# Three att buffers, and another order of the att, z and xw tiles on VectorE and ScalarE

**Profiler page.** The page is one execution under the profiler, slowest core; times in us unless marked ns, Lnnn a source line. Parts: engine busy times, 40 slices in busy tenths (PEclk is TensorE's granted clock), DMA queues, the critical chain, the costliest instruction groups (busy, mean ns, idle before and its releaser), DMA issues.

```text
span 1070.4 us, 17375 instructions
## 1 busy us (share of the span) xinstructions
PE 988.4 (92%) x5953; PEld 593.4 (55%) x5953; DVE 777.0 (73%) x2370; ACT 634.4 (59%) x1228; POOL 396.2 (37%) x373
## 2 busy tenths in 40 slices
PE   8897998989899898999989899898989989898997
PEld 5655746456464654646465464645646464563664
DVE  5885685958678596777859677685967769596656
ACT  2775566565666656656665665656566665656423
POOL 0424343333444334344433434333353434334301
PEclk9998999999999999999999999999999999999999
DMA  7010221404123140422414032141312314132111
GB/s 256 1 40 21 60 61 60 119 5 134 42 73 105 60 118 2 121 58 61 118 60 108 11 109 69 61 118 39 100 40 100 79 60 118 29 72 79 28 40 52
DMA packets 87655, 77.31 MB, mean 72 GB/s; under 512 B 64704, under 2 KB 65552, under 8 KB 85776
## 3 DMA queue, kind: packets, MB, share of 16 engines
q1 hardware_dynamic: 86896, 76.04, 24.7%
q10 hardware_dynamic: 672, 0.17, 0.1%
HBM read 43.52 MB, written 16.95 MB: 56 GB/s over the span
## 4 chain that ended last, share of the span: by engine, by line
PE 56%; ACT 14%; DVE 10%; issue 6%; DMA 5%; POOL 2%; ACTq 1%; DVEq 0%; POOLq 0%
PE bank L306 17%; PE bank L308 17%; PE bank L307 17%; ACT att_hi L707 4%; DMA ab_row<-ab_line 4%; ACT bank L696 3%; DVE att L1242 3%; DVE xw_lo L1167 3%; PE bank L538 2%; ACT z_hi L788 2%; POOL att_lo L1659 2%; ACT xw_hi L742 2%; DMA ab_line<-ab_out 1%; PE bank L573 1%; DVE qk L1166 1%
## 5 line engine op out<-in xcount | busy, mean ns | idle before, releaser
L1659 POOL TENSOR_TENSOR att_lo<-att,att_hi 128x512 f16<-128x512 f32 x128 | 148.9, 1164 | 164.0 <-ACT att_hi L707 162.8
L306 PE MATMUL bank<-ht_hi,z_hi 128*128 128x256 f16 x512 | 139.8, 273 | 5.0 <-ACT y L736 5.0
L307 PE MATMUL bank<-ht_lo,z_hi 128*128 128x256 f16 x512 | 139.7, 273 | 0.0
L308 PE MATMUL bank<-ht_hi,z_lo 128*128 128x256 f16 x512 | 139.7, 273 | 0.0
L1358 DVE TENSOR_TENSOR z_lo<-bank,z_hi 128x512 f16<-128x512 f32 x128 | 87.6, 685 | 60.6 <-ACT z_hi L788 60.6
L707 ACT ACTIVATE att_hi<-att 128x512 f16<-128x512 f32 x128 | 80.2, 627 | 81.5 <-DVE att L1242 80.7
L1629 POOL TENSOR_TENSOR att_lo<-h,att_hi 128x512 f16<-128x512 f32 x60 | 74.1, 1257 | 116.3 <-ACT att_hi L834 71.2
L1645 POOL TENSOR_TENSOR x_lo<-x_in,x_hi 128x1024 f16<-128x1024 f32 x28 | 59.1, 2131 | 144.4 <-ACT x_hi L830 144.4
L788 ACT ACTIVATE z_hi<-bank 128x512 f16<-128x512 f32 x128 | 75.2, 588 | 44.3 <-PE bank L308 43.9
L306 PE MATMUL bank<-att_hi,xw_hi 128*128 128x512 f16 x224 | 85.3, 381 | 15.0 <-POOL att_lo L1659 15.0
L1242 DVE SCALAR_TENSOR_TENSOR att<-ab_row,u_col,bank 128x512 f32<-128x512 f32 x120 | 88.9, 741 | 12.0 <-POOL att_lo L1659 7.1
(11 more groups left out here) (216 smaller groups left out, 2506.0 us busy)
## 6 DMA issues: line engine op xcount, KB each, us to landing
x_in<-in_x SPq DMA_DIRECT2D x16, 1024.0 KB, 5.2
out_y<-o SPq DMA_DIRECT2D x30, 512.0 KB, 5.4
ab_row<-ab_line SPq DMA_DIRECT2D x14, 1024.0 KB, 4.7
uv_row<-q_line SPq DMA_DIRECT2D x14, 512.0 KB, 4.3
agg_t<-in_wl SPq DMA_DIRECT2D x4, 256.0 KB, 3.2
y<-in_wg SPq DMA_DIRECT2D x1, 1024.0 KB, 7.8
o<-in_wv SPq DMA_DIRECT2D x1, 1024.0 KB, 9.9
h<-in_woT SPq DMA_DIRECT2D x1, 1024.0 KB, 12.1
```

The costliest lines, as they stand in the source:

```text
L306: pe.matmul(dst, ah, bh, start=(i == 0 and first), stop=False, skip_group_check=skip)
L307: pe.matmul(dst, ah, bl, start=False, stop=False, skip_group_check=skip)
L308: last = pe.matmul(dst, al, bh, start=False, stop=(i == n - 1), skip_group_check=skip)
L1659: pool.tensor_tensor(att_lo[:, n[0], n[1], :], att[:, g % 2, :], att_hi[:, n[0], n[1], :], ALU.subtract).then_inc(s["att_lo_done"], 1)
```

**Starting point.**

| | before |
|---|---|
| median of 3 runs | 1074.2 us (1070.7 to 1075.14) |
| profiled execution, its own time | 1072.15 us |
| its span | 1070.4 us |
| TensorE matmuls busy | 988.4 us (92%) |
| VectorE busy | 777.0 us (73%) |
| ScalarE busy | 634.4 us (59%) |
| GpSimd busy | 396.2 us (37%) |
| DMA, mean | 72 GB/s |

**Reference program.**

```python
# layer 0: attention over the 512 nodes of each graph
q = einsum('c,bcn->bn', wq, x); k = einsum('c,bcn->bn', wk, x)
s = q[:, None, :] + k[:, :, None]
att = softmax(where(s > 0, s, 0.01 * s), axis=-1)
agg = einsum('bcn,bmn->bcm', x, att)
x = layernorm(x + relu(einsum('oc,bcm->bom', adj, agg) + bm[None, :, None]))
# layer 1: two Gram matrices over the 256 rows, masked, normalized and gated
z_l = einsum('bnd,ed->bne', x, W_lang); z_g = einsum('bnd,ed->bne', x, W_grav)
A_l = maximum(cosines of z_l, 0) * not_eye
A_g = exp(-squared distances of z_g / (2 * sigma**2)) * not_eye
K = w_l * rows_normalized(A_l * adj) + (1 - w_l) * rows_normalized(A_g * adj)
x = layernorm(x + einsum('bne,de->bnd', K @ einsum('bnd,ed->bne', x, W_V), W_O))
```

**Patch.** The att tile gets a third buffer, and att tile g waits for att_lo of tile g - 3. VectorE's order becomes att 0, att 1, z_lo 3, z_lo 4, att 2, z_lo 5, att 3, att 4, z_lo 6, att 5, z_lo 7, att 6, xw_lo 0 and 1, att 7, xw_lo 2 to 7. ScalarE's order changes among vb, z_hi, att_hi and xw_hi tiles as the diff shows. The first step of the loop has a small change of the same kind. TensorE's program, the DMAs and the arithmetic are the same.

```diff
-        att = sb("att", [2, N])
+        att = sb("att", [3, N])
 # ScalarE; att_hi_tile reads att[:, g % 3, :]
                 def xw_and_att_hi():
-                    for g in range(5, 8):
-                        if new:
-                            xw_hi_tile(p, 2 * g - 10)
-                            xw_hi_tile(p, 2 * g - 9)
-                        att_hi_tile(q, g)
-                        if g == 5:
-                            vb_tile(q, 7)
+                    att_hi_tile(q, 5)
+                    vb_tile(q, 7)
                     if new:
-                        xw_hi_tile(p, 6)
-                        xw_hi_tile(p, 7)
+                        xw_hi_tile(p, 0)
+                    att_hi_tile(q, 6)
+                    if new:
+                        xw_hi_tile(p, 1)
+                        xw_hi_tile(p, 2)
+                    att_hi_tile(q, 7)
+                    if new:
+                        for k in range(3, 8):
+                            xw_hi_tile(p, k)
 # ScalarE, steady step
                     z_hi_tile(3)
-                    for g in range(5):
-                        att_hi_tile(q, g)
-                        if g != 2:
-                            z_hi_tile(g + 4 if g < 2 else g + 3)
-                        vb_tile(q, g + 2)
+                    att_hi_tile(q, 0)
+                    z_hi_tile(4)
+                    vb_tile(q, 2)
+                    att_hi_tile(q, 1)
+                    z_hi_tile(5)
+                    vb_tile(q, 3)
+                    att_hi_tile(q, 2)
+                    vb_tile(q, 4)
+                    z_hi_tile(6)
+                    att_hi_tile(q, 3)
+                    vb_tile(q, 5)
+                    att_hi_tile(q, 4)
+                    z_hi_tile(7)
+                    vb_tile(q, 6)
                     xw_and_att_hi()
 # VectorE, att_tile
-                wait(dve, s["att_lo_done"], 8 * q + g - 1)
-                dve.scalar_tensor_tensor(out=att[:, g % 2, :], ...)
+                wait(dve, s["att_lo_done"], 8 * q + g - 2 if g > 2 else 8 * q)
+                dve.scalar_tensor_tensor(out=att[:, g % 3, :], ...)
 # VectorE
                 def xw_and_att():
-                    for g in range(5, 8):
-                        if new:
-                            xw_lo_tile(p, 2 * g - 10)
-                            xw_lo_tile(p, 2 * g - 9)
-                        att_tile(q, g)
+                    att_tile(q, 6)
                     if new:
-                        xw_lo_tile(p, 6)
-                        xw_lo_tile(p, 7)
+                        xw_lo_tile(p, 0)
+                        xw_lo_tile(p, 1)
+                    att_tile(q, 7)
+                    if new:
+                        for k in range(2, 8):
+                            xw_lo_tile(p, k)
 # VectorE, steady step
                     att_tile(q, 0)
+                    att_tile(q, 1)
                     z_lo_tile(3)
-                    for g in range(1, 5):
-                        att_tile(q, g)
-                        z_lo_tile(g + 3)
+                    z_lo_tile(4)
+                    att_tile(q, 2)
+                    z_lo_tile(5)
+                    att_tile(q, 3)
+                    att_tile(q, 4)
+                    z_lo_tile(6)
+                    att_tile(q, 5)
+                    z_lo_tile(7)
                     xw_and_att()
```

More of the change, by code:

```diff
@@ L706, in att_hi_tile @@
                 act.wait_ge(s["att_done"], 8 * q + g + 1)
-                act.activation(att_hi[:, g // NC, g % NC, :], att[:, g % 2, :], ACT.Copy)\
+                act.activation(att_hi[:, g // NC, g % NC, :], att[:, g % 3, :], ACT.Copy)\
                    .then_inc(s["att_hi_done"], 1)
@@ L898, in step @@
                         att_hi_tile(1, g)
+                        z_hi_tile(g + 3)
                         vb_tile(1, g + 2)
-                        z_hi_tile(g + 3)
                         if g == 1:
@@ L1240, in att_tile @@
                     dve.wait_ge(s["den_sum_done"], 8 * (q - 1))
-                wait(dve, s["att_lo_done"], 8 * q + g - 1)
-                dve.scalar_tensor_tensor(out=att[:, g % 2, :], in0=a_row[:, j, :], scalar=u_col[:, j, n:n + 1],
+                wait(dve, s["att_lo_done"], 8 * q + g - 2 if g > 2 else 8 * q)
+                dve.scalar_tensor_tensor(out=att[:, g % 3, :], in0=a_row[:, j, :], scalar=u_col[:, j, n:n + 1],
                                          in1=vb_of(q, g), op0=ALU.mult, op1=ALU.max)\
@@ L1494, in step @@
                             constants()
+                    att_tile(1, 5)
                     z_lo_tile(7)
@@ L1658, in step @@
                         n = (g // NC, g % NC)
-                        pool.tensor_tensor(att_lo[:, n[0], n[1], :], att[:, g % 2, :], att_hi[:, n[0], n[1], :],
+                        pool.tensor_tensor(att_lo[:, n[0], n[1], :], att[:, g % 3, :], att_hi[:, n[0], n[1], :],
                                            ALU.subtract).then_inc(s["att_lo_done"], 1)
```

**Estimate beforehand.** TensorE was taken to bound a steady step except in one stretch; 1.69 us plus about 0.8 us gave 2.5 us in 13 steps, 32 us of 1074, hence 1042 us, 8 times in 10 between 1029 and 1058.

**After the run.** New time over old: 0.9576, so faster.

| | before | after |
|---|---|---|
| median | 1074.67 us (4 runs, 1070.7 to 1076.02) | 1028.93 us (4 runs, 1025.82 to 1030.14) |
| ratio after / before | | 0.9576, 95% interval 0.9543 to 0.9609 |
| profiled execution, its span | 1070.4 us | 1023.7 us |
| TensorE matmuls busy | 988.4 us (92%) | 982.8 us (96%) |

The account below looks back on a forecast made before the run.

Parts of the forecast that it names:

- The ring between ScalarE and VectorE: Among xw tiles, att_hi precedes two xw_hi, att follows their two xw_lo; claimed to cause 1.69 and 1.17 us waits a step.
- The wait for the row maxima: TensorE's wait at k_rows, 1.69 us a step; claimed to go away, as k_rows finds its maxima ready.
- The maxima were forecast four microseconds earlier: Row maxima on VectorE: claimed to come near 608.5 instead of 612.28, four microseconds earlier.
- The turn of about 2.6 us: Between ScalarE and VectorE: from att_hi at 607.84 to the end of the next att at 610.32, about 2.6 us.
- About 0.8 us of the 1.17 us for xw_lo goes: TensorE's wait for xw_lo: about 0.8 us of 1.17 us a step goes, xw_lo 3 being done about 1 us earlier.
- The wait for att_lo before agg_product(0) stays: TensorE ahead of agg_product(0): the wait, 1.03 us a step, stays because ScalarE's chain to att_hi 3 is as long.
- The danger that the prediction named, a doubled wait: Before agg_product(0): att_hi 3 behind z_hi 6 doubles the wait, giving about 1082 us; slower by over 0.5% had chance 0.06.
- What follows agg_product(2) moves with TensorE: Later in the step: work behind agg_product(2) moves with TensorE, and the wait for y, 0.39 us a step, with it.
- 2.5 us in each of 13 steps, 32 us: Steady steps that load new xw tiles: 2.5 us saved in each of 13, or 32 us of 1074.
- The other steps give little: Steps other than the 13 steady ones that load new xw tiles: claimed to give little, no figure stated.

**Why the time fell, and why the prediction was right but too small.**

The main cause: VectorE makes att tiles 5 and 6 ahead of the xw tiles and att 7 behind only two of them. Before, ScalarE and VectorE took turns among the xw tiles: three times an att_hi waited for an att that stood behind two xw_lo tiles. From xw_hi 0 to the row maxima this chain took 9.99 us, where TensorE's own work from xw_hi 0 to k_rows, which needs the maxima, takes 7.03 us. TensorE stood still for the difference, with 1.16 us shown for xw_lo and 1.69 us for the maxima in every step. After the change the chain takes 5.77 us, and all but 0.18 us of these stops is gone. With three buffers and VectorE's order changed and ScalarE's left as it was, the kernel took 1023.22 us (ratio 0.9527), no more than with the full change (1028.93 us, 0.9576). With the third buffer and no order changed it took 1066.83 us (0.9935), and with both orders changed and two buffers 1033.92 us (0.9634).

One sum holds for every kernel in which xw_hi 0 starts as soon as TensorE has the first xw product: when k_rows waits for the maxima, TensorE's late starts together are the chain, plus 0.22 us of hand-over, less its own 7.03 us. It is bookkeeping, but it ties the two stops together. A late start is read from start to start; the idle time shown is about 0.16 us less for each.

| kernel | chain | chain + 0.22 - 7.03 | late starts (xw products + k_rows) | idle shown |
|---|---|---|---|---|
| before, att 5 to 7 among the xw tiles | 9.99 us | 3.18 us | 1.32 + 1.85 us | 1.16 + 1.69 us |
| att 6 and 7 among them | 8.58 us | 1.77 us | 0 + 1.77 us | 0 + 1.61 us |
| the same, att_hi 5 and vb 7 ahead of xw_hi 0 | 8.11 us | 1.30 us | 0 + 1.31 us | 0 + 1.14 us |
| VectorE's order alone | 5.86 us | below 0 | 0.27 + 0 us | none |
| the full change | 5.77 us | below 0 | 0.18 + 0 us | none |

In the last two the maxima come early enough, and one xw_lo tile on the way is still a little late.

Point by point:

- **The ring between ScalarE and VectorE is what TensorE waits for, and the change breaks it: right.** The wait for the row maxima was forecast to go, 1.69 us a step, and went, from 23.6 us in all to none. The maxima were forecast four microseconds earlier; the chain to them is 4.2 us shorter. The turn of about 2.6 us is 2.59 us from one att_hi to the next; the two ends that the prediction names, 607.84 and 610.32, are 2.48 us apart.
- **About 0.8 us of the 1.17 us for xw_lo goes: too small.** The start of that xw product was 1.32 us late, and 0.18 us of lateness is left, at the next product. The 0.8 us was reasoned from xw_lo 3 coming about 1 us earlier, and it did, by 0.88 us after xw_hi 0. But the stop was ahead of xw product 6, which waits for xw_lo 2, and xw_lo 2 comes 1.61 us earlier.
- **The wait for att_lo before agg_product(0) stays, as ScalarE's chain up to att_hi 3 is as long as before: wrong.** In undisturbed steps it grew from 0.53 to 0.90 us. z_hi 6 now stands ahead of att_hi 3 on ScalarE; with ScalarE's old order the wait is 0.42 us. The danger that the prediction named, a doubled wait, was real, and cost 0.4 us a step where 1.0 us was feared.
- **What follows agg_product(2) moves with TensorE: right.** The wait for y behind it is 0.37 us in undisturbed steps, before and after, and nothing of the gain was given back later in the step.
- **2.5 us in each of 13 steps, 32 us: a little small.** The undisturbed period fell by 2.67 us. Of late starts 1.32 - 0.18 us went ahead of the xw products and 1.85 us ahead of k_rows, k_rows itself runs 0.05 us shorter, and 0.37 us came back at att_lo. The 13 periods fell by 35.8 us.
- **The other steps give little: this is the step that failed most.** They gave 10.9 us of the 46.7: 6.4 us up to the first steady step and 4.5 us behind the last. Of the 6.4 us, 2.0 us are the attention of the first pair ahead of the loop, whose order is the same and which the third buffer alone speeds up by as much; the prediction put the buffer at nothing. The first step of the loop loses its own wait for the maxima, 1.59 us, and a stretch of 6.1 us at half clock. Behind the last period the wait of 2.65 us in front of the second half of the attention is gone, and 3.4 us at half clock with it. Half of these two stretches, some 5 us, is an estimate of what the clock cost there, and no run ties it to the change, as shown below.

So the main mechanism was right and the sum was short by 13 us; the measured 1028.93 us lie at the very lower end of the range, 1029 to 1058 us. A second estimate, made after the result, was that taking away one of the three turns (att_hi waiting for an att made behind two xw_lo tiles) would be enough, and it failed. With att 5 alone moved ahead of the xw tiles on VectorE, and two turns left, the kernel took 1051.83 us: the turn was worth 1.41 us of chain and not 2.6 us, and TensorE, freed of the stop for xw_lo, arrived at the next one earlier.

The stretch at half clock of the first step, before: busy time of each engine, granted clock (PEclk) and DMA in two windows, the second behind three stops of 2.25, 1.03 and 0.77 us. By the 0.88 of the first window the clock fell ahead of the last of them.

```profile
core 0: us, PE busy (x) PEld busy (x) DVE busy (x) ACT busy (x) POOL busy (x), PEclk, DMA share, GB/s
86.00:89.60 3.60, 1.67 (x12) 1.02 (x12) 2.73 (x5) 3.60 (x8) 2.45 (x3) 0.88 0.01 2
89.60:95.70 6.10, 5.91 (x28) 3.87 (x29) 3.55 (x11) 3.21 (x8) 2.17 (x2) 0.51 0.00 0
```

The same work after, behind stops of 1.49, 0.49 and 0.78 us:

```profile
84.00:87.00 3.00, 1.67 (x12) 1.01 (x12) 2.73 (x6) 3.00 (x7) 3.00 (x3) 1.00 0.01 3
87.00:93.00 6.00, 4.43 (x35) 3.12 (x36) 4.33 (x16) 4.37 (x13) 3.48 (x4) 1.00 0.00 0
```

At 0.51 TensorE took 6.1 us for 28 matmuls; after, 35 matmuls fit in 6.0 us with 1.6 us of idle time among them. Shorter stops do not explain it by themselves. With att 6 and 7 left among the xw tiles, and att_hi 5 and vb 7 ahead of xw_hi 0, the stops were again 1.49, 0.49 and 0.78 us, and the stretch behind the last of them ran at half clock:

```profile
87.20:93.00 5.80, 5.37 (x25) 3.50 (x26) 3.53 (x14) 3.31 (x9) 2.31 (x2) 0.50 0.00 0
```

What decides it is open. The mean granted clock of the kernel before was 0.991 to 0.997 in its executions beside the six kernels, and that of the changed one 0.996 to 0.997, so a small part of the gain in the medians can be the clock's too.

**What to carry to other kernels.**

Where two engines hand tiles to each other in their program order, measure the whole chain from the first tile that the bottleneck engine releases to the value it needs back, and set it against that engine's own time for the work between; the stops in between share this one difference, and when one of them alone is removed, what is left of it stands at the next. Read a stop from start to start, since the idle time shown can be less. Make the tiles that need nothing from the bottleneck ahead of the stretch in which the engines alternate, and look at each engine's order by itself, as one engine's may carry all of the gain, as VectorE's did here, and the other's cost a little. Count the first and last steps of a pipelined loop in the sum too.

**What the runs showed of the hardware.**

- A stop of TensorE costs about 0.16 us more than the idle time that a view shows for it, since rows of matmuls overlap and idle time counts from the end of a row: a matmul of 258 columns has a row of 0.27 us and the next starts after 0.11 us, one of 512 columns 0.38 and 0.215 us. Before the change, 1.16 us of idle time went with a start that was 1.32 us late, and 1.69 us with one that was 1.85 us late. A start that is less late shows no idle time at all, as the 0.18 us that are left in the changed kernel.
- Reckoned from start to start the undisturbed periods add up to within 0.03 us. With att 6 and 7 left among the xw tiles the period was 61.53 us, 1.63 us over the 59.90 us of the full change: 1.77 us at k_rows and 0.05 us in it, less the 0.18 us. With the orders changed among the xw tiles only it was 60.30 us, 0.40 us over: four xw products start late, by 0.15, 0.04, 0.38 and 0.47 us, less the 0.18 us, and the wait for att_lo is 0.49 us shorter.
- TensorE's granted clock fell to half behind some stops of about two microseconds and not behind others. In the changed kernel one stop of 2.21 us, in front of 633.59 us, was followed by 2.4 us at a granted clock of 0.50, with matmuls of 0.63 us for 0.38 us:

```profile
633.60:635.00 1.40, 1.40 (x6) 0.58 (x7) 1.14 (x2) 1.40 (x4) 1.04 (x1) 0.89 0.01 6
635.10:637.50 2.40, 2.40 (x7) 0.86 (x6) 0.10 (x1) 0.44 (x1) 1.09 (x1) 0.50 0.00 0
```

  Behind a stop of 2.06 us before the change (in front of 662.95 us), and of 2.75 us in the kernel with att 6 and 7 left among the xw tiles (in front of 713.11 us), matmuls kept their full pace. The two levels are those that the Trainium skill names (TensorE: Matmul & The Clock Gate, What's actually happening), 1.2 and 2.4 GHz; the rows at 0.50 and 1.00 agree, with the matmuls of 512 columns 0.43 and 0.215 us apart.
